# Layer 1 causal attention: scores on 64-row halves, maxima and exponentials on merged bank pairs, zeros by GpSimd, four part buffers

**Profiler page.** The page is one execution under the profiler, slowest core; times in us unless marked ns, Lnnn a source line. Parts: engine busy times, 40 slices in busy tenths (PEclk is TensorE's granted clock), DMA queues, the critical chain, the costliest instruction groups (busy, mean ns, idle before and its releaser), DMA issues.

```text
span 789.4 us, 12656 instructions
## 1 busy us (share of the span) xinstructions
PE 657.5 (83%) x4825; PEld 413.6 (52%) x4825; DVE 561.3 (71%) x984; ACT 444.2 (56%) x717; POOL 283.6 (36%) x161
## 2 busy tenths in 40 slices
PE   3559999997898689999987898456887798989896
PEld 2136676675444356766665454223565555556443
DVE  5798999995255579999973378547899576667201
ACT  3829999994211479999983134132222465556664
POOL 4445665660030456666640644310554100000000
PEclk9869999999899989999999899757898999999899
DMA  6400000000000000000000002053000000000000
GB/s 208 107 1 1 1 1 2 1 2 1 0 1 0 1 0 2 1 2 2 1 2 1 0 1 61 18 142 100 1 1 0 4 2 3 2 5 1 30 15 14
DMA packets 17191, 14.57 MB, mean 18 GB/s; under 512 B 6082, under 2 KB 15212, under 8 KB 17132
## 3 DMA queue, kind: packets, MB, share of 16 engines
q1 hardware_dynamic: 17132, 13.76, 6.1%
HBM read 6.22 MB, written 1.05 MB: 9 GB/s over the span
## 4 chain that ended last, share of the span: by engine, by line
PE 38%; DVE 11%; issue 5%; ACT 2%; SPq 2%; DMA 1%; POOL 1%; DVEq 0%; ACTq 0%; POOLq 0%
PE pE L1470 5%; DVE nm L976 4%; PE pA L1354 3%; PE pC L1263 3%; PE pB L1361 3%; SPq L324 2%; PE pB L1219 2%; PE pE L1302 2%; PE pC L1184 1%; PE pE L1188 1%; PE pB L1273 1%; PE pA L1287 1%; PE pE L1244 1%; PE pA L1288 1%; PE pA L1356 1%
## 5 line engine op out<-in xcount | busy, mean ns | idle before, releaser
L976 DVE TENSOR_REDUCE nm<-pA 128x1 f32<-128x512 f32 (+3 forms) x224 | 109.5, 530 | 40.3 <-PE pA L1356 39.9
L373 POOL TENSOR_TENSOR arena<-arena 128x512 f32<-128x512 f32 x64 | 85.4, 1357 | 117.5 <-ACT arena L560 64.0
L382 POOL TENSOR_TENSOR rn<-ss,mhalf 128x16 f32<-128x16 f32 x32 | 104.8, 3275 | 14.5 <-DVE ss L843 11.5
L644 ACT ACTIVATE arena<-pB 128x512 f32<-128x512 f32 x136 | 78.3, 602 | 45.3 <-PE pB L1363 42.2
L1354 PE MATMUL pA<-arena 128*128 128x512 bf16 (+3 forms) x256 | 68.5, 310 | 20.4 <-DVE nm L976 12.9
L1263 PEld LDWEIGHTS pC<-arena 128*128 128x128 f32 x512 | 61.5, 196 | 17.4 <-ACT arena L520 17.1
L1263 PE MATMUL pC<-arena 128*128 128x128 f32 x512 | 66.6, 284 | 2.7 <-ACT arena L520 2.6
L1361 PE MATMUL pB<-arena 128*128 128x512 bf16 (+3 forms) x217 | 56.1, 303 | 3.3 <-ACT arena L644 3.3
L1219 PE MATMUL pB<-identf,arena 128*128 128x128 f32 x256 | 37.6, 293 | 23.6 <-DVE arena L879 22.8
L516 ACT ACTIVATE arena<-pB 64x512 f32<-64x512 f32 x64 | 37.9, 592 | 31.0 <-PE pB L1219 30.4
L497 ACT ACTIVATE arena<-pC,b1e_sb 128x512 f32<-128x512 f32 (+1 forms) x24 | 16.4, 684 | 60.5 <-PE pC L1184 60.5
(11 more groups left out here) (225 smaller groups left out, 1532.0 us busy)
## 6 DMA issues: line engine op xcount, KB each, us to landing
arena<-arena SPq DMA_DIRECT2D x24, 128.0 KB
arena<-arena SPq DMA_DIRECT2D x48, 64.0 KB
arena<-wqkv SPq DMA_DIRECT2D x2, 768.0 KB, 5.0
x_tok<-x SPq DMA_DIRECT2D x4, 256.0 KB, 4.1
out<-lru_out SPq DMA_DIRECT2D x4, 256.0 KB, 2.3
arena<-w SPq DMA_DIRECT2D x2, 341.0 KB
rope_sb<-rope SPq DMA_DIRECT2D x1, 512.0 KB, 4.0
arena<-wo SPq DMA_DIRECT2D x2, 256.0 KB
```

The lines of the kernel that those rows point to most:

```text
L373: pool.tensor_tensor(ropeA[:, v].rearrange("p (h d) -> p h d", h=HEADS), raw[:, g % 2, v].rearrange("p (h d) -> p h d", h=HEADS), table[:, ...
L382: pool.tensor_tensor(rn[:, g % 2, :], ss[:, g % 2, :], mhalf[:, :], ALU.pow).then_inc(s("rn_done"), 1)
L644: act.activation(dst, src, ACT.Exp).then_inc(s("e_done"), 1)
L976: dve.tensor_reduce(nm[:, b % 2, qt, 2 * r + heads.start:2 * r + heads.stop], src, AX.X, ALU.max, negate=True).then_inc(s("m_done"), 1)
```

**Timings so far.**

| what | value |
| --- | --- |
| time, median of 3 runs | 794.37 us (792.57 to 795.25) |
| profiled execution, own time | 791.27 us |
| profiled execution, span | 789.4 us |
| mean granted TensorE clock | 0.937 |
| TensorE busy | 657.5 us (83%) |
| VectorE busy | 561.3 us (71%) |
| ScalarE (ACT) busy | 444.2 us (56%) |
| GpSimd busy | 283.6 us (36%) |
| instructions | 12656 |

**Reference program.**

```python
xn = _layernorm(x, axis=-1)
q = split_heads(einsum('bsd,kd->bsk', xn, q_proj_weight))   # (4, 16, 512, 8)
k = split_heads(einsum('bsd,kd->bsk', xn, k_proj_weight))
v = split_heads(einsum('bsd,kd->bsk', xn, v_proj_weight))
scores = einsum('bhtc,bhkc->bhtk', q, k) * 8 ** -0.5
scores = where(tril(ones(512, 512)), scores, -inf)
attn = softmax(scores, axis=-1)
out = einsum('bhtk,bhkc->bhtc', attn, v)
x = x + einsum('bsv,dv->bsd', out, o_proj_weight) + _L1_ffn_ref(xn, w_gate, w_up, w_down)
```

**Modification.**

- Scores: each matmul reads the 64 rows of one head instead of all 128 rows with the other head's rows at zero. `q_pack` loses its dimension for the head, the 8192 columns of the second half are no longer there to be zeroed, and the q packs need 6 DMAs a batch instead of 12.
- Maxima: the two heads of a pair lie in the two banks of one PSUM pair and are reduced by one instruction, four per step instead of seven. One bank pair (`pA`) up to step 8, `pA` and `pC` in turn from step 9 on.
- Exponentials: three per step instead of five (2 x 512, 2 x 512, 2 x 256 columns), from one bank pair `pB`, from three pairs in the last ten steps.
- Masks: the query scores keep their mask matmuls, where one matmul can serve two tiles; the key scores have none. GpSimd writes zeros over the forbidden half of the exponentials' diagonal tiles, two `affine_select` per pair, and the value matmuls wait for them.
- Part buffers: four, one for each batch, so no projection waits for a pack DMA. The memsets of the packs come one batch earlier.

```diff
@@ -35,15 +35,18 @@
 
 QUANTS = (("weights", 0),) + tuple(("tokens", b) for b in range(BATCH)) + tuple(("hidden", u) for u in range(TILES // 2))
 WORK = 13824
-Q_PACK1, K_PACK = WORK + 8 * TOK // 2, WORK + 16 * TOK // 2
+K_PACK = WORK + 8 * TOK // 2
+PART_AT = K_PACK + 8 * TOK // 2 + TILES * 16 * 9
 TWO_BF16_ONES = float(np.array(0x3F803F80, np.uint32).view(np.float32))
 LAG = 10
 PAIRS1 = BATCH * 16 // 2
 PT_SLOTS = 4
+PT_WIDTH = 12 * P
 UNIT = 2 * I1
 UNITS = TILES // 2
 TAIL = PAIRS1 - LAG
 STEPS = PAIRS1 + LAG + 3
+ROOMY = UNITS + 1
 PT_AT = (0, 512, 1024, 896)
 Q_PARTS = (0, 0, 1, 1, 0, 2)
 K_PARTS = (0, 1, 0, 1, 2, 0)
...
@@ -178,8 +181,8 @@
         pf = spent_weights[:, 0:2048].rearrange("p (s n) -> p s n", s=2)
         xn2T = spent_weights[:, 2048:2560]
         sq_at = live_weights + 2 * HID + 7 * D
-        pparts = [arena[:, at:at + 3 * 512].bitcast(bf16).rearrange("p (n a t) -> p n a t", n=2, a=3)
-                  for at in (sq_at + 512, sq_at + 1024 + 2048 + 1536)]
+        pparts = [arena[:, PART_AT + i * 1536:PART_AT + (i + 1) * 1536].bitcast(bf16).rearrange("p (n a t) -> p n a t", n=2, a=3)
+                  for i in range(BATCH)]
         q_tok = prob_base[:, 1024:2048].rearrange("p (s n) -> p s n", s=2)
         c_tok = wrow[:, 0:512]
         xqT = xs_flat[:, 0:TOK].rearrange("p (b n) -> p b n", b=BATCH)
...
@@ -192,11 +195,11 @@
         cur[0] = 0
 
         cur[0] = 0
-        pT1 = take(PT_SLOTS * 2 * 1280).rearrange("p (s a n) -> p s a n", s=PT_SLOTS, a=2)
+        pT1 = take(PT_SLOTS * 2 * PT_WIDTH).rearrange("p (s a n) -> p s a n", s=PT_SLOTS, a=2)
         assert cur[0] <= WORK
 
         cur[0] = WORK
-        q_pack = take(2 * 8 * TOK // 2, bf16).rearrange("p (a r t) -> p a r t", a=2, r=8)
+        q_pack = take(8 * TOK // 2, bf16).rearrange("p (r t) -> p r t", r=8)
         k_pack = take(8 * TOK // 2, bf16).rearrange("p (r t) -> p r t", r=8)
         v_aug = take(TILES * H1 * (DH1 + 1)).rearrange("p (t h c) -> p t h c", t=TILES, h=H1)
         oaug = xs_flat[:, 0:512]
...
@@ -224,12 +227,11 @@
                 return wrow[:, :], c_w
             return (q_tok[:, b % 2, :], c_tok) if kind == "tokens" else (q_hid[b % 4], c_hid)
 
-        def prob_bank(e, u):
-
-            if e < TAIL:
-                return pB[:, u % 2, :]
-            n = (5 * (e - TAIL) + u) % 4
-            return (pB, pA)[n // 2][:, n % 2, :]
+        def max_pair(k, p):
+
+            return (pA, pC)[(3 * k + p) % 2] if k >= ROOMY else pA
+
+        PHASES = ((0, 512), (512, 1024), (1024, 1280))
 
         S = {}
 
...
@@ -302,16 +304,10 @@
 
                 sp.wait_ge(s("proj_l"), b + 1)
                 v = slice(b * SEQ, (b + 1) * SEQ)
-                for j, part in enumerate(K_PARTS):
-                    sp.wait_ge(s("packs_set"), 3)
-                    src = pparts[b % 2][:, 1, part, :]
-                    sp.dma_start(k_pack[j:P:8, :, v], src).then_inc(s(f"packed{b}"), 16)
-                for a in (1, 0):
-                    sp.wait_ge(s("packs_set"), 3 if a else 5)
-                    h = slice(64 * a, 64 * a + 64)
-                    for j, part in enumerate(Q_PARTS):
-                        src = pparts[b % 2][h, 0, part, :]
-                        sp.dma_start(q_pack[64 * a + j:64 * a + 64:8, a, :, v], src).then_inc(s(f"packed{b}"), 16)
+                for n, rows, ready in ((1, k_pack, 2), (0, q_pack, 4)):
+                    sp.wait_ge(s("packs_set"), ready)
+                    for j, part in enumerate(K_PARTS if n else Q_PARTS):
+                        sp.dma_start(rows[j:P:8, :, v], pparts[b][:, n, part, :]).then_inc(s(f"packed{b}"), 16)
 
             for b in range(BATCH):
                 pack(b)
...
@@ -398,17 +394,16 @@
 
                         pool.wait_ge(s("roped"), LAYERS * NT)
                         pool.wait_ge(s("scored"), LAYERS * NT)
-                        pool.memset(arena[:, Q_PACK1:K_PACK], 0.0).then_inc(s("packs_set"), 1)
                         pool.wait_ge(s("o_ps"), LAYERS * NT)
                         pool.wait_ge(s("oT_ps"), LAYERS * NT)
                         pool.memset(v_aug[:, :, :, DH1:DH1 + 1], 1.0).then_inc(s("vaug_zero"), 1)
                     half = 4 * TOK // 2
-                    if l == 1 and b in (1, 2):
-                        at = K_PACK + (b - 1) * half
+                    if l == 1 and b in (0, 1):
+                        at = K_PACK + b * half
                         pool.memset(arena[:, at:at + half], TWO_BF16_ONES).then_inc(s("packs_set"), 1)
-                    if l == 1 and b in (3, 4):
+                    if l == 1 and b in (2, 3):
                         pool.wait_ge(s("y_ps"), LAYERS * BATCH)
-                        at = WORK + (b - 3) * half
+                        at = WORK + (b - 2) * half
                         pool.memset(arena[:, at:at + half], 0.0).then_inc(s("packs_set"), 1)
 
             for u in range(UNITS):
@@ -419,6 +414,17 @@
                 pool.wait_ge(s("q_sub"), n + 1)
                 pool.tensor_tensor(blocks, blocks, qsc[:, n % 2, 0:UNIT // QB].unsqueeze(2).broadcast_to([P, UNIT // QB, QB]),
                                    ALU.mult).then_inc(s("q_out"), 1)
+
+            zero = pool.to_reg(0.0)
+            for e in range(PAIRS1):
+
+                slot = pT1[:, e % PT_SLOTS, :, :].rearrange("p a (k c) -> p (a k) c", c=P)
+                pool.wait_ge(s("e_done"), 6 * e + 4)
+                v = slot[:, 7:20:12, :]
+                pool.affine_select(v, v, [[0, 2], [1, P]], ALU.is_ge, zero, base=0, channel_multiplier=-1).then_inc(s("e_masked"), 1)
+                pool.wait_ge(s("e_done"), 6 * e + 6)
+                v = slot[:, 0:24:4, :]
+                pool.affine_select(v, v, [[0, 6], [1, P]], ALU.is_ge, zero, base=0, channel_multiplier=-1).then_inc(s("e_masked"), 1)
 
 
         @block.scalar
...
@@ -464,7 +470,6 @@
                 act.activation(xn2T, pC[:, 1, :], ACT.Copy).then_inc(s("xn2T_done"), 1)
                 if b >= 2:
                     act.wait_ge(s("proj_l"), b - 1)
-                    act.wait_ge(s(f"packed{b - 2}"), PACKED)
                 act.wait_ge(s("proj_ps"), 2 * b + 1)
                 act.activation(pf[:, b % 2, 0:512], pC[:, 1, :], ACT.Copy, scale=float(DH1) ** -0.5).then_inc(s("proj_done"), 1)
                 act.wait_ge(s("v1_ps"), b + 1)
...
@@ -608,12 +613,17 @@
                     act.wait_ge(s("onT_ps"), b + 1)
                     act.activation(on1T, pE[:, 1, :], ACT.Copy).then_inc(s("onT_done"), 1)
 
-            def prob_units(e):
+            def exponentials_causal(e):
 
                 slot = pT1[:, e % PT_SLOTS, :, :]
-                return ((slot[:, 0, 0:512], prob_bank(e, 0)), (slot[:, 1, 0:512], prob_bank(e, 1)),
-                        (slot[:, 0, 512:1024], prob_bank(e, 2)), (slot[:, 1, 512:1024], prob_bank(e, 3)),
-                        (slot[:, :, 1024:1280], prob_bank(e, 4).rearrange("p (a n) -> p a n", a=2)))
+                if e >= PT_SLOTS:
+                    act.wait_ge(s("pv_ps"), (e - PT_SLOTS) // 2 + 1)
+                for p, (lo, hi) in enumerate(PHASES):
+                    act.wait_ge(s("e_ps"), 6 * e + 2 * p + 2)
+                    pair = (pB, pA, pC)[p] if e >= TAIL else pB
+                    act.activation(slot[:, :, lo:hi], pair[:, :, 0:hi - lo], ACT.Exp).then_inc(s("e_done"), 2)
+                    if p == 0:
+                        yield
 
             for k in range(STEPS):
                 e = k - LAG
@@ -633,19 +643,10 @@
                 if e == 2:
 
                     act.wait_ge(s("down_added"), UNITS)
-                if e in (1, 3):
-
-                    act.wait_ge(s(f"packed{2 + e // 2}"), PACKED)
-
-                for u, (dst, src) in enumerate(prob_units(e)) if probs else ():
-                    act.wait_ge(s("e_ps"), 5 * e + u + 1)
-                    if e >= PT_SLOTS and u == 0:
-                        act.wait_ge(s("pv_ps"), (e - PT_SLOTS) // 2 + 1)
-                    act.activation(dst, src, ACT.Exp).then_inc(s("e_done"), 1)
-                    if u == 1:
-                        if 3 <= k < UNITS + 3:
-                            hidden_copied(k, 1)
-                        drain_values(e)
+                for _ in exponentials_causal(e) if probs else ():
+                    if 3 <= k < UNITS + 3:
+                        hidden_copied(k, 1)
+                    drain_values(e)
                 if not probs:
                     drain_values(e)
                 if k % 8 == 0 and 1 <= k // 8 <= BATCH:
...
@@ -967,17 +968,13 @@
                 if k < PAIRS1:
 
                     b, r = divmod(k, 8)
-                    for i, (unit, heads, qt, src) in enumerate((
-                            (0, slice(0, 1), 3, pA[:, 0, :]), (1, slice(1, 2), 3, pA[:, 1, :]),
-                            (2, slice(0, 1), 2, pA[:, 0, 0:384]), (2, slice(0, 1), 0, pA[:, 0, 384:512]),
-                            (3, slice(1, 2), 2, pA[:, 1, 0:384]), (3, slice(1, 2), 0, pA[:, 1, 384:512]),
```

(134 more changed lines are left out.)

**Estimate beforehand.** It took a pack DMA wait before the pair loop, then the loop's scores, maxima and serial exponentials, to decide the time: 794.4 - 11 - 6 - 2 + 2 = 777 us, range 766 to 788.

**After the run.** Change in run time: +2.0%.

| what | before | after |
| --- | --- | --- |
| time, median (range) | 794.11 us (792.57 to 795.25) | 809.14 us (807.22 to 812.53) |
| ratio to before | 1 | 1.0199, 95% interval 1.0171 to 1.0226 |
| profiled span | 789.4 us | 808.4 us |
| mean granted TensorE clock | 0.937 | 0.907 |
| TensorE instructions (matmuls) | 4825 | 4505 |

The kernel became 2% slower; faster was forecast. The profiled spans split at four marks: the first gate matmul of the pair loop, and the ends of the first and of the last DMA that carries maxima into the pack.

The account below looks back on a forecast made before the run.

Parts of the forecast that it names:

- four terms: Whole kernel: 11 us off before the pair loop, 6 off the steady steps, 2 off the first ten, 2 on at the end.
- one named danger: Pair loop: halves run in turn or the clock falls with idle time; 0.9 us a step, near 800 us; slower 0.06.
- The steady steps were to gain 6 us: Pair loop, steady steps: half the score work, no key masks, serial exponentials; two steps about 9.9 us, 6 us off.
- The 10.67 us that the forecast started from: Pair loop before the change: two steps with their value matmuls, 2.27 us of it the values.
- the forecast's 4.0 us a step: Pair loop: ACT's 2.64 us plus three fills of 0.45 us each, some of it under the value matmuls.
- Halves side by side: Pair loop scores: score work halves if two 64-row halves run side by side on TensorE.
- Four buffers were to give 11 us before the loop: Before the pair loop: four buffers remove batch 2's 14.12 us copy wait; memsets and q packs shrink too; 11 us off.
- The first ten steps were to gain 2 us: First ten steps of the pair loop: bound by VectorE, 2 us off.
- The tail was to lose 2 us: Last ten steps and the very end: value matmuls wait for GpSimd's zeros, 2 us on.

**Why the prediction was wrong.**

The forecast was 777 us, 17 us faster; measured were 809.1 us, 15 us slower. It had four terms and one named danger.

**The main cause: TensorE's granted clock in the steady pair steps.** These 24 steps grew from 129.9 to 156.7 us while their granted clock fell from 0.99 to 1.00 to 0.77 to 0.85. The change takes half of the score work off TensorE (3584 columns a step instead of 7168, counted from the two kernels, with halves that run side by side counted once) and leaves a chain (fill, exponential, next fill) that it waits in. So the engine pauses several times a step, the clock drops to its 1.2 GHz level for stretches, and there the value matmuls take 4.38 us instead of 2.27. With useless 64-row matmuls added where TensorE waited, the clock was 0.93 to 1.00, the steps took 140.5 us, and the whole kernel was 0.6% above the kernel before instead of 2.0%. Added work can shorten them only through the clock, so at least 16 of the 26.8 us are the clock's. With the exponentials on single banks again the clock of these steps was 0.85 to 0.93 and they took 143.1 us. That run both shortens TensorE's waits and gives it more work, since the two heads' key scores no longer run side by side; which of the two lifts the clock isn't shown. The Trainium skill, "TensorE: Matmul & The Clock Gate", section "What's actually happening", says that the throttled state is the default and activity releases it; that added work shortened the kernel agrees.

**The steady steps were to gain 6 us (two steps 9.9 us instead of 10.7).** This was the step of the reasoning that failed, twice over. The time of two steps was worked out at a full clock, which was doubted only under the dangers. And even at the full clock the steady steps lose. With the added matmuls, the middle one of the three batches of eight steps ran at a clock of 1.00. Four pairs of steps, counted from its first value matmuls, took 12.03, 11.79, 10.70 and 12.6 us, 47.1 us in all; before they took 10.67, 10.83, 10.33 and 12.0, 43.8 us in all. The 10.67 us that the forecast started from is the first of these, which holds a batch's extra transposes; a plain pair took 9.5 to 10.3 us. Here is one step of the changed kernel at the full clock, from its timeline (start, us, instructions, idle before):

```profile
656.92 0.39 PE L1355 MATMUL pC<-arena 64*128 64x512 bf16 x2
...
657.25 0.28 PE L1359 MATMUL pC<-mask_sb,identb 128*128 128x128 bf16 x2
657.46 0.39 PE L1371 MATMUL pB<-arena 64*128 64x512 bf16 x2
...
657.98 1.02 ACT L624 ACTIVATE arena<-pB 128x1024 f32<-128x1024 f32 x1 [0.36 <-PE pB L1371]
...
659.06 0.39 PE L1371 MATMUL pB<-arena 64*128 64x384 bf16 x4 [0.66 <-ACT arena L624]
...
659.55 1.02 ACT L624 ACTIVATE arena<-pB 128x1024 f32<-128x1024 f32 x1
...
660.63 0.28 PE L1371 MATMUL pB<-arena 64*128 64x256 bf16 x2 [0.85 <-ACT arena L624]
...
660.84 0.66 PE L1477 MATMUL pE<-identf,xs 128*128 128x128 f32 x4
```

The fills of 0.52 and 0.49 us (657.46 to 657.98, 659.06 to 659.55) were nearly as estimated, 0.45. The third exponential (0.60 us, in the forecast's 4.0 us a step) runs under the values or transposes behind it and is not in the sum below. The missed term is the first one: the query scores and mask of the first phase stand in TensorE's queue ahead of the key scores, 0.54 us a step (656.92 to 657.46), after each run of value matmuls or transposes. The step is 0.54 + 0.52 + 1.02 + 0.06 + 0.49 + 1.02 + 0.06 + 0.21 = 3.92 us; two of them with 2.27 us of values and 0.59 us of transposes make 10.7 us. What comes once a batch is added in full: the output projection 1.09 us (11.79), four transposes and a wait for VectorE 1.33 us (12.03). In the kernel before, the same two pairs of steps were only 0.50 and 0.34 us longer than a plain one. The merged pair itself costs 0.5 to 0.6 us of a plain pair of steps: with exponentials on single banks again and all else as changed, two steps took 10.1 to 10.2 us at the full clock, and the kernel 799.6 us.

**Halves side by side.** Right: pairs of 64-row matmuls of 512 columns appear as one piece of 0.39 us (656.92 above), and one 128-row matmul of 512 columns took 0.38 us in the kernel before.

**Four buffers were to give 11 us before the loop.** 8.5 us came, and not from the buffers: with two buffers put back the loop still started at 528.5 us against 528.8 (one profile each; over all the variants of the changed kernel it started between 528.1 and 530.7). The 14 us wait for the pack DMA was real, but the DMA itself waited. Timeline of the kernel before:

```profile
505.09 3.51 POOL L412 MEMSET arena<- 128x4096 f32 x1
508.63 3.76 SPq L314 DMA_DIRECT2D arena<-arena  x6
512.50 3.79 SPq L308 DMA_DIRECT2D arena<-arena  x6
514.16 0.60 ACT L469 ACTIVATE arena<-pC 128x512 f32<-128x512 f32 x1 [14.12 <-DMA arena<-arena]
```

GpSimd's memset of the q pack came at 505.1 us, and the last six pack DMAs of batch 0 right behind it. The change moves the memset a batch earlier, to 489.7 us, and with it the DMAs: the copy no longer waits for one, with four buffers or with two. That the memset is the cause is read from these traces; it was not put back alone, nor were the larger packs.

**The first ten steps were to gain 2 us;** they lost 2.2. **The tail was to lose 2 us;** in the profile it gained 1.5. Both are small, and the tail varies with its clock: 41.4 us at a clock of 0.94 here, but 43.4 to 45.7 us at 0.80 to 0.85 in four other kernels with the same tail, against 42.9 us before. So the gain of 1.5 us is the clock of this one profile.

**The danger on the other side** named the fall of the clock with TensorE's idle time, and an end near 800 us. Its own price, 0.9 us a step over 32 steps, is 29 us, which on the 777 gives 806. It was the case that came, but it got 6 chances in 100, and it priced longer fills, not the value matmuls at 4.38 us. The windows of before showed the signs: the clock was 1.00 with TensorE busy about nine tenths of the time, and had fallen to 0.83 where it was busy six tenths (600 to 620 us).

Of the last 10.6 us between the steady steps with the added matmuls (140.5 us) and those before (129.9 us), 3.3 us lie in the middle batch, at a clock of 1.00. They are the chain's, since its steps took the same 3.92 us with the added matmuls as without. Still open: how the 6.4 us of the first batch, which ran at a clock of 0.93, divide between clock and chain.

**What to carry to other kernels.**

When a change takes much of TensorE's work away and leaves it waiting on a short chain, price the stretch at half the clock too, above all the matmuls that the change doesn't touch; less matmul work made this kernel 2% slower, and useless matmuls won more than half of it back. Do it for the chain at the full clock as well: here it lost 3.3 us in eight steps where 2 us were expected as gain. Measure the step before on a plain one, without what comes once a batch; a chain without slack pays that in full. When a wait ends with a DMA, look at what the DMA waited for before counting on another buffer. On an in-order queue, whatever stands between the freeing of a bank and its next fill belongs to the chain, here 0.54 us a step.

**What the runs showed of the hardware.**

The clock fell without a long pause. Windows of 2 us of the kernel after (start and end, length, busy us (instructions) of TensorE, its weight loads, VectorE, ACT and GpSimd, granted clock, DMA share, GB/s):

```profile
672.00:674.00 2.00, 1.88 (x20) 0.55 (x12) 0.95 (x1) 0.54 (x1) 0.00 (x0) 0.84 0.00 0
674.00:676.00 2.00, 0.72 (x8) 0.33 (x8) 2.00 (x4) 1.94 (x3) 0.00 (x0) 1.00 0.00 0
676.00:678.00 2.00, 1.44 (x6) 0.82 (x6) 0.44 (x3) 0.65 (x2) 1.14 (x2) 0.51 0.00 0
678.00:680.00 2.00, 1.78 (x8) 0.95 (x8) 0.17 (x1) 0.00 (x0) 0.13 (x1) 0.50 0.00 0
```

It had just come back (0.84, 1.00), and fell again to 0.5 at 676 us after stops of 0.66 and 0.85 us for ACT; steps of the same pattern kept the full clock from 690 to 716 us.

Changing between 64-row and 128-row matmuls costs about 0.11 us each time at the full clock. In a row of 64-row passes of 512 columns (384 and 128) for both heads, three passes took 0.65 us, 0.22 each; the same pass followed by a mask on 128 rows took 0.32 us. A mask of 512 columns (256 for each head) followed by a 64-row pass also took 0.32 us, in the run that issued the query scores three times (643.12 to 643.44). Timeline of the run with 64-row matmuls added:

```profile
644.63 0.82 PE L1355 MATMUL pA<-arena 64*128 64x384 bf16 x12
...
645.28 0.38 PE L1361 MATMUL pA<-arena 64*128 64x384 bf16 x4
645.60 0.39 PE L1365 MATMUL pA<-mask_sb,identb 128*128 128x256 bf16 x2
```

In the kernel before, where all have 128 rows, a mask started 0.21 us after its scores of 512 columns (661.47 to 661.68), in the same bank, and the next matmul 0.06 us after a mask of 128 columns:

```profile
661.41 0.22 PE L1356 MATMUL pA<-mask_sb,identb 128*128 128x128 bf16 x1
...
661.47 0.38 PE L1361 MATMUL pB<-arena 128*128 128x512 bf16 x1
```

The changed kernel has six such changes a step around its masks, 0.6 us by this price (an estimate), part of it on the chain. The Trainium skill, "TensorEngine Tiling (Array Packing)", section "Key Properties", says that changing the tiling mode drains TensorE; it gives no price, and the trace agrees with the rule. The measured price explains why issuing the query scores three times filled TensorE. It is probably part of why the key masks as matmuls were dear; that wasn't shown.
